# Edge maxima of a graph attention: split before they are turned, inside the attention's block, with the first mask made by VectorE

## The edit

The stage that turned and stored the maxima is gone as a block of its own. Its work is done at the beginning of the attention's block: VectorE negates and splits the maxima while they lie on 128 partitions (16 tiles by 8 heads), TensorE turns the three parts together (24 columns) by bf16 matmuls with the identity, ScalarE and VectorE each move two of the four banks, and one DMA stores them. The loads of the first head, but for its maxima, and two groups of counts are issued ahead of that store; the maxima are loaded when it has landed, then the second head and the last group. The rows of ones beside the keys are set by GpSimd, not by VectorE. In the edge maximum VectorE makes the mask of the first tile, and GpSimd begins with the second.

```diff
@@ edge_max_stage: VectorE @@
+            dve.wait_ge(k.ring[0].sem, k.ring[0].count(32))
+            dve.wait_ge(k.aux.sem, k.aux.count(2))
+            dve.nop(nofuse=True)
+            dve.tensor_scalar(mask[:, 0, :], counts[:, 0, :], 0.0, NEVER, ALU.is_equal,
+                              ALU.mult).then_inc(k.aux.sem, 1)
...
             pool.wait_ge(k.astep.sem, k.astep.count(2))
-            with pool.Fori(0, T // 2) as i:
+
+            def mask_of(i, b):
+                pool.wait_ge(k.ring[b].sem, i * 16 + k.ring[b].count(32))
+                pool.wait_ge(k.step.sem, i * 2 + k.step.count(b - 1))
+                pool.nop(nofuse=True)
+                pool.tensor_scalar(mask[:, b, :], counts[:, b, :], 0.0, NEVER, ALU.is_equal,
+                                   ALU.mult).then_inc(k.aux.sem, 1)
+
+            pool.wait_ge(k.aux.sem, k.aux.count(3))
+            mask_of(0, 1)
+            with pool.Fori(1, T // 2) as i:
                 for b in range(2):
-                    pool.wait_ge(k.ring[b].sem, i * 16 + k.ring[b].count(32))
-                    pool.wait_ge(k.step.sem, i * 2 + k.step.count(b - 1))
-                    pool.nop(nofuse=True)
-                    pool.tensor_scalar(mask[:, b, :], counts[:, b, :], 0.0, NEVER, ALU.is_equal,
-                                       ALU.mult).then_inc(k.aux.sem, 1)
+                    mask_of(i, b)
...
-def edge_max_out_stage(k, top, m_dram):
...
@@ edge_attention_stage @@
-def edge_attention_stage(k, q_dram, k_dram, v_dram, m_dram, out):
+def edge_attention_stage(k, top, q_dram, k_dram, v_dram, m_dram, out):
...
     rsum = w3[:, 5408:5412].rearrange("p (t a) -> p t a", t=4)
     more = w3[:, 5632:5632 + RING * CH].rearrange("p (r n) -> p r n", r=RING)
 
+    split = w3[:, 7680:7680 + T * 12].bitcast(BF16).rearrange("p (t a h) -> p t a h", t=T, a=3)
+    rest = w3[:, 7872:7872 + T * HEADS].rearrange("p (t h) -> p t h", t=T)
+    turned = k.big[1][0:3 * HEADS, 0:N // 2].bitcast(BF16)
+
...
             pool.sem_inc(k.aux2.sem, 8)
+            for b in range(2):
+                pool.memset(keys[64:96, b, 1, :], 1.0).then_inc(k.key_ones.sem, 1)
+                pool.wait_ge(k.key_ones.sem, k.key_ones.count(b + 1))
...
-            def load_head(i, hp, b):
+            def load_maxima(i, hp, b):
+                sp.dma_start(qs[DH:DH + 3, b, 1, :], m_dram[:, bass.ds(hp * 2 + b, 1), bass.ts(i, CH)]
+                             .rearrange("a h n -> (a h) n")).then_inc(k.ring[b].sem, 16)
+
+            def load_head(i, hp, b, maxima=True):
 
                 sp.wait_ge(k.astep.sem, i * (HEADS * T) + hp * (2 * T) + k.astep.count((b + 1) * T))
                 s = k.ring[b].sem
...
                 sp.dma_start(qs[0:DH, b, 0, :], qh).then_inc(s, 16)
                 sp.dma_start(qs[DH:P, b, 0, :], qh).then_inc(s, 16)
                 sp.dma_start(qs[0:DH, b, 1, :], ql).then_inc(s, 16)
-                sp.dma_start(qs[DH:DH + 3, b, 1, :], m_dram[:, bass.ds(hp * 2 + b, 1), bass.ts(i, CH)]
-                             .rearrange("a h n -> (a h) n")).then_inc(s, 16)
+                if maxima:
+                    load_maxima(i, hp, b)
                 sp.dma_start(vals[:, b, :, 0:2 * DH], v_dram[:, :, bass.ds(hp * 2 + b, 1), :]
                              .rearrange("p s h d -> p (s h) d")).then_inc(s, 16)
 
-            sp.wait_ge(k.loaded.sem, k.loaded.count(4))
-            for b in range(2):
-                load_head(0, 0, b)
-            for g in range(4):
-                load_counts(0, g)
+            sp.wait_ge(k.loaded.sem, k.loaded.count(2))
+            sp.wait_ge(k.key_ones.sem, k.key_ones.count(2))
+            load_head(0, 0, 0, maxima=False)
+            load_counts(0, 0)
+            load_counts(0, 1)
+            sp.wait_ge(k.part_moved.sem, k.part_moved.count(4))
+            sp.dma_start(m_dram.rearrange("a h n -> (a h) n"), turned).then_inc(k.part_stored.sem, 16)
+            load_counts(0, 2)
+            sp.wait_ge(k.part_stored.sem, k.part_stored.count(16))
+            load_maxima(0, 0, 0)
+            load_head(0, 0, 1, maxima=False)
+            load_maxima(0, 0, 1)
+            load_counts(0, 3)
...
             pe.sem_inc(k.aux.sem, RING)
+
+            pe.wait_ge(k.part.sem, k.part.count(6))
+            for t in range(T):
+                last = pe.matmul(k.bank[t // 4][0:3 * HEADS, t % 4 * P:(t % 4 + 1) * P],
+                                 split[:, t, :, :].rearrange("p a h -> p (a h)"), k.ident[:, :], start=t % 4 == 0,
+                                 stop=t % 4 == 3, skip_group_check=True)
+                if t % 4 == 3:
+                    last.then_inc(k.part_turned.sem, 1)
...
+            for c in (1, 3):
+                act.wait_ge(k.part_turned.sem, k.part_turned.count(c + 1))
+                act.activation(turned[:, c * CH:(c + 1) * CH], k.bank[c][0:3 * HEADS, :],
+                               ACT.Copy).then_inc(k.part_moved.sem, 1)
             for n in range(2):
                 exponential(0, n)
...
             for b in range(2):
-                dve.memset(keys[64:96, b, 1, :], 1.0).then_inc(k.loaded.sem, 1)
                 dve.memset(vals[:, b, :, 2 * DH:], 1.0).then_inc(k.loaded.sem, 1)
+
+            dve.tensor_scalar(rest, top, -1.0, None, ALU.mult).then_inc(k.part.sem, 1)
+            for a in range(3):
+                dve.wait_ge(k.part.sem, k.part.count(2 * a + 1))
+                dve.tensor_copy(split[:, :, a, :], rest).then_inc(k.part.sem, 1)
+                if a < 2:
+                    dve.wait_ge(k.part.sem, k.part.count(2 * a + 2))
+                    dve.tensor_tensor(rest, rest, split[:, :, a, :], ALU.subtract).then_inc(k.part.sem, 1)
+            for c in (0, 2):
+                dve.wait_ge(k.part_turned.sem, k.part_turned.count(c + 1))
+                dve.tensor_copy(turned[:, c * CH:(c + 1) * CH], k.bank[c][0:3 * HEADS, :]).then_inc(k.part_moved.sem, 1)
...
-        edge_max_out_stage(k, top, m_dram)
```

More of the change, by code:

```diff
@@ L120, in __init__ @@
         self.hot_used = sig("one_hots_used")
+        self.key_ones = sig("rows_of_ones_by_keys")
+        self.part = sig("maxima_parts")
+        self.part_turned = sig("maxima_parts_turned")
+        self.part_moved = sig("maxima_parts_moved")
+        self.part_stored = sig("maxima_parts_stored")
         self.queue = []
@@ L3126, in edge_attention_stage @@
     n = pairs * 2 * T
+    k.key_ones.base += 2
+    k.part.base += 6
+    k.part_turned.base += 4
+    k.part_moved.base += 4
+    k.part_stored.base += 16
     done(k, full=n, valued=n, lo=2 * pairs * len(on_vector), aux2=2 * pairs * len(on_pool) + 8, aux=n + RING,
          upper=2 * pairs * len(on_vector), hi=2 * pairs * len(on_pool), astep=n + 2 * T, stat=2 * pairs + 2,
-         step=8 * pairs, loaded=4, squared=2 * pairs + 1)
+         step=8 * pairs, loaded=2, squared=2 * pairs + 1)
     for b in range(2):
@@ L3232, in layer1_graph @@
         edge_max_stage(k, q_dram, top)
-        edge_max_out_stage(k, top, m_dram)
-        edge_attention_stage(k, q_dram, k_dram, v_dram, m_dram, heads_out)
+        edge_attention_stage(k, top, q_dram, k_dram, v_dram, m_dram, heads_out)
         transpose_stage(k, attended_tile, a)
```

## The computation

```python
edge_index = jnp.stack([src, dst])   # 34816 edges over 2048 nodes; H = 8, DH = 64, L = 2
...
tgt, srcidx = edge_index[1], edge_index[0]
x = src
for l in range(L):
    q = ((x @ Wq[l].T + bq[l]) * scaling).reshape(n, H, DH)
    k = (x @ Wk[l].T).reshape(n, H, DH)
    v = (x @ Wv[l].T).reshape(n, H, DH)
    scores = jnp.einsum('ehd,ehd->eh', q[tgt], k[srcidx])
    m = jax.ops.segment_max(scores, tgt, num_segments=n)
    p = jnp.exp(scores - m[tgt])
    s = jax.ops.segment_sum(p, tgt, num_segments=n)
    w = p / (s[tgt] + 1e-16)
    agg = jax.ops.segment_sum(w[:, :, None] * v[srcidx], tgt, num_segments=n)
    attn = agg.reshape(n, D) @ Wo[l].T + bo[l]
...
```

## Baseline

| of the kernel before | us |
|---|---|
| median of 3 runs | 6475.78 (6469.78 to 6477.61) |
| profiled execution, its time | 6469.65 |
| its span | 6467.9 |
| TensorE matmuls busy | 5348.4 (83%) |
| VectorE busy | 4029.2 (62%) |
| ScalarE busy | 1987.3 (31%) |
| GpSimd busy | 1850.3 (29%) |

### Profiler output for the unedited kernel

One profiled execution on the slowest core, in us unless ns is written; L12 is line 12 of the kernel. 1 busy time (PEld: TensorE's weight loads), 2 busy tenths in 40 slices (PEclk: granted clock), 3 DMA queues, 4 the chain that ended last, 5 costly groups with the idle time before them and its releaser, 6 DMA issues. The chain is left out here.

```text
span 6467.9 us, 111611 instructions
## 1 busy us (share of the span) xinstructions
PE 5348.4 (83%) x32296; PEld 2827.5 (44%) x32297; DVE 4029.2 (62%) x6494; ACT 1987.3 (31%) x3450; POOL 1850.3 (29%) x1466
## 2 busy tenths in 40 slices
PE   8979599988897879996886999477879877968898
PEld 3444244443343246652333666244434764433343
DVE  7864711335346978885597888765463666454665
ACT  0142111022220048862103887112322343320221
POOL 0013212001024347752433776201313320330110
PEclk9978699988999989998998999778989998879999
DMA  1031111111114134521312443013011001121101
GB/s 38 0 148 38 51 61 44 54 54 59 46 46 123 48 73 107 119 55 43 122 49 69 107 107 80 10 39 122 25 60 52 0 0 44 50 83 46 39 18 36
DMA packets 364161, 382.25 MB, mean 59 GB/s; under 512 B 197776, under 2 KB 262992, under 8 KB 363008
## 3 DMA queue, kind: packets, MB, share of 16 engines
q1 hardware_dynamic: 364032, 380.69, 19.7%
HBM read 292.35 MB, written 79.89 MB: 58 GB/s over the span
## 5 line engine op out<-in xcount | busy, mean ns | idle before, releaser
L314 PE MATMUL banks<-weights,store 128*128 128x512 bf16 (+3 forms) x7080 | 1410.7, 355 | 148.7 <-PEq L742 36.5
L314 PE MATMUL banks<-store 128*128 128x512 bf16 (+3 forms) x5344 | 1037.6, 343 | 188.6 <-DVE moments L2789 115.3
L314 PE MATMUL banks<-store,weights 128*128 (+1 forms) x4368 | 987.0, 388 | 138.1 <-PEq L3142 78.4
L314 PEld LDWEIGHTS banks<-weights,store 128*128 (+1 forms) x7080 | 685.9, 101 | 856.4 <-issue 228.4
L526 POOL TENSOR_TENSOR store<-tmp,store 128x512 f32 (+2 forms) x412 | 466.1, 1135 | 1986.5 <-ACT store L502 1571.2
L314 PEld LDWEIGHTS banks<-store 128*128 128x128 bf16 (+2 forms) x5344 | 438.5, 98 | 762.8 <-DVE moments L2789 239.1
L3040 ACT ACTIVATE banks<-banks 128x512 f32<-128x512 f32 x1024 | 594.3, 584 | 517.6 <-PE banks L2996 515.7
L314 PEld LDWEIGHTS banks<-store,weights 128*128 128x128 bf16 x4368 | 433.0, 100 | 692.4 <-issue 183.5
L2789 DVE CUSTOM_DVE_ANT_0 store<-banks,store 128x2048 bf16<-128x2048 f32 x256 | 574.9, 2289 | 51.2 <-POOL store L2808 35.9
L2934 POOL TENSOR_TENSOR store<-store 128x512 bf16<-128x512 f32 x384 | 439.2, 1157 | 254.3 <-ACT store L3051 254.3
L2995 PE MATMUL banks<-store 128*128 128x512 bf16 x1024 | 393.6, 384 | 70.3 <-DMA store<-v_dram 56.3
(11 more groups left out here) (375 smaller groups left out, 7094.4 us busy)
## 6 DMA issues: line engine op xcount, KB each, us to landing
store<-k_dram SPq DMA_DIRECT2D x192, 256.0 KB
store<-at_dram SPq DMA_DIRECT2D x80, 512.0 KB, 5.2
store<-xn_dram SPq DMA_DIRECT2D x9, 4096.0 KB
xn_dram<-tmp SPq DMA_DIRECT2D x128, 256.0 KB, 2.0
store<-v_dram SPq DMA_DIRECT2D x64, 512.0 KB
store<-a_dram SPq DMA_DIRECT2D x48, 512.0 KB, 4.5
store<-q_dram SPq DMA_DIRECT2D x96, 128.0 KB, 2.9
store<-q_dram SPq DMA_DIRECT2D x192, 64.0 KB
```

Of the source, the lines that this page charges most:

```text
L314: last = pe.matmul(out, stationary, moving, start=start and n == 0, stop=stop and n == len(pairs) - 1, skip_group_check=True)
```

## Timing with the edit

Change in run time: -0.72%.

The changed kernel takes 6426.78 us (median, 6423.64 to 6432.66) against 6473.15 us of the kernel before timed beside it: a ratio of 0.9928, with a 95% interval of 0.9915 to 0.994. That is 46 us less, and 39 to 55 by the interval (0.006 and 0.0085 of 6473).

The account below looks back on a forecast made before the run. Two ramps in each layer, where nothing else runs, were taken to pass every microsecond saved to the end. About 17 us and 1.4 us make 18.4 a layer, 37 in both: 6475.8 less 37 is 6439 us, range 6426 to 6453.

Parts of the forecast that it names:

- The first load needs only the memsets and starts 4.5 us behind the last maxima: Start of the attention: first load waits only for GpSimd's memsets, keeping about 4.5 of 8.4 us between store and load.
- The splitting and turning lie under the loads: Start of the attention: splitting on 128 partitions and turning are small and hidden under the first loads; no size given.
- The first head and two groups of counts take 13 us, the store's landing and the load back 3 to 4 more, the first product 2 more; so 17 us gained: Start of the attention: loads there near 2315, maxima back about 2318.5, first product near 2320.5; about 17 us gained.
- The second head and the last counts come later but are not missed: Attention's first tiles: second head and last counts arrive later than before, but are needed only 11 or 12 tiles on.
- The first mask brings 1.4 us and not 6, since TensorE is waited for: Start of the edge maximum: VectorE's quick mask gains only 1.4 us, as TensorE's first head is whole near 1995.
- The way to the other side, stalls of 20 us in the first pair: Each layer's first pair: second head arrives late behind store and load back, stalls over 20 us, about 6485 us; slower 0.03.

## Review

### Why the prediction was right, and where it was short

The prediction said 6439 us, 37 us less; the kernel took 6426.78, 46 us less, and inside the range by less than 1 us (its low end was 6426). The direction and the places were right; one term of the sum was short by some 3 us a layer, and what the clock brings was no term at all.

The main cause of the 46 us is that the attention's first loads start 18.7 us (first layer) and 18.9 us (second) sooner. Before, 14.4 us of turning and splitting, then a store, a barrier and memsets stood ahead of them: they began 22.8 us behind the copy of the last maxima, and now they begin after 4.1. The 18.7 us are the 14.4 that no longer stand ahead, and the 8.4 from the store to the first load that became 4.1; what the merging and what the move of the memsets to GpSimd brings of the latter was not run apart. All of the 18.7 arrives at VectorE's first product, which came 39.7 and 40.2 us behind that copy before, and comes 20.3 and 19.4 behind it after: 19.4 and 20.8 us less, 40 of the 46 (from the first load to the first product 16.9 and 17.2 us went by before, 16.2 and 15.3 after). That it is the early start in the main, and neither the quick splitting nor the order of loads by itself, is shown by putting each back: with the old splitting in the merged block the first product came 0.9 and 0.6 us later, with the old order of loads 2.8 and 3.3 us later (a kernel with both put back was not run). Each of them was worth more alone, without the merged block: the quick splitting 21 us in all (6453.94 against 6474.93), the order 13 us (6462.13). They do not add up with the merging, since they shorten what it hides.

Point by point:

- *The first load needs only the memsets and starts 4.5 us behind the last maxima.* Right: 4.1 us, in every kernel with the merged block.
- *The splitting and turning lie under the loads.* Right: done 7.8 us behind the copy, while the store was not issued before 10.8; made 4 us later it cost under 1 us.
- *The first head and two groups of counts take 13 us, the store's landing and the load back 3 to 4 more, the first product 2 more; so 17 us gained.* The mechanism held: TensorE's last wait is the load of the maxima, and the store, waited for during 6.4 us, stands behind loads, since one issued 4 us later was waited for only 3.2 us. The size failed, and most of all in the store's landing and the load back: the head and the two groups of counts had landed 12.8 and 11.8 us behind the first load, where 13 were counted, but from there to the first score it was 1.7 us, where 3 to 4 were. The store went in its turn while those loads ran and landed 0.3 us behind them, so hardly more than the load back was left to pay. From first load to first score 14.5 and 13.5 us went by where 16.5 were counted, and the first product followed 1.8 us later. The gain was 19.4 and 20.8 us, 3.1 more in each layer than the 17 said.
- *The second head and the last counts come later but are not missed.* Right: the first 16 products take 15.3 us in both layers, and before they took 17.0 and 18.2.
- *What the clock does.* This was no term of the sum at all, and it was worth 1.7 and 2.9 us. Before, TensorE stopped after its first scores, because VectorE waited for counts, and it ran at a granted clock of 0.50 (1.2 GHz) for 16.6 and 19.3 us from its first score; after, for 5.7 and 4.9. With the quick splitting alone, where the loads start sooner and the stop stays, it was 17.4 and 17.3; with the order of loads changed alone, where the stop is gone, 4.6 and 5.9. So the stop, not the late start, is what kept the clock low there. That the low clock costs the products their time shows in one start without a stop in which it was granted late as well (12.1 us after the first score, the kernel with the old splitting put back): TensorE was busy in 12.09 of those 12.10 us, and the first 16 products took 18.2 us instead of 15.3.
- *The first mask brings 1.4 us and not 6, since TensorE is waited for.* Right: the first reduction came 1.5 and 1.7 us sooner behind the first load of counts, VectorE waited 5.66 us for TensorE, and with the mask given back to GpSimd 1.5 us were lost in each layer.
- *The way to the other side, stalls of 20 us in the first pair.* Did not happen in any kernel with the merged block.

The sum by the traces: 40.2 us to the first products, 4.6 in the first 16 products, 3.1 to the first reductions, 48 in all. The steps of the edge maximum itself bring 1.8 us in the first layer and 0.5 in the second (last section), so 50, within the 39 to 55 us of the measured interval. From the first load of the first edge maximum to the end, the two traces differ by 48 us; the stretches that the change doesn't touch vary by 2 to 3 us each way from trace to trace.

### What to carry to other kernels

When several parts of a change shorten the same wait, their gains alone (here 11 us and 6 us in each layer) say little about their gains together (under 1 and 3 us); ask for each what would end the wait if it were put back. A store that a later load depends on can be as late as the loads queued ahead of it (here it landed 0.3 us behind them, 6.4 us after its issue), so work that prepares it gains little by being faster than these: made 4 us later, it cost under 1 us. And in a ramp count the stops of TensorE separately: a stop of 5 us behind its first scores went with a clock of 0.50 for 16.6 to 19.3 us, and the first 16 products then took 1.7 to 2.9 us longer.

### What was not expected of the hardware

Two VectorE operations of 128x128 that read one tensor took 1.75 and 1.82 us while GpSimd's two memsets of 1.8 us each ran, and 0.23 us in the kernel where no memset ran beside them. The second of them ended at 2309.27, the second memset at 2309.18. The Trainium skill, page "SBUF — State Buffer", section "SBUF: two separate sides", describes a pair of ports that GpSimd and VectorE's two-port modes hold for a whole instruction while the other blocks; these rows agree with that.

TensorE's clock rose 4.3 to 6.5 us after the first score in nine of the ten starts of the attention in which nothing stopped it, and 16.6 to 19.3 us after it in the four in which VectorE waited for counts. The tenth, in the first layer of the kernel with the old splitting put back, took 12.1 us, and its first 16 products 18.2 us instead of 15.3. What set it apart isn't known: there the clock had fallen 0.9 us behind the copy of the last maxima, risen for 3.4 us behind the f32 turning and fallen again 11.8 us ahead of the first score; in the second layer of the same kernel it stayed full until 5.7 us behind the copy, and rose 4.6 us after the first score.

In the first layer, every second step from one tile's maxima to the next took 18.9 us in the three kernels in which VectorE makes the first mask and GpSimd's loop starts one round later, and 19.14 us in the four others, 0.25 us in each of seven steps. In the second layer all took 18.89 us; there the other steps took 18.55 us in the kernel before and in the one with the order of loads changed alone, and 18.49 us in the five others, 0.5 us in all, which the mask doesn't explain. The cause of both stays open.
